# A new order for the start-up of a fused attention and recurrence kernel, and extra products in its last tiles

### Which function is being tuned?

```python
def _norm(x):
    return jnp.sqrt(jnp.sum(x * x, axis=-1, keepdims=True)).clip(EPS)      # EPS = 1e-07
def logmap0(x):
    n = _norm(x)
    return jnp.arctanh(jnp.clip(n, EPS, MAX_TANH_ARG)) * x / n             # MAX_TANH_ARG = 1 - 1e-05
def expmap0(v):
    n = _norm(v)
    return jnp.tanh(n) * v / n
def mobius_add(x, y):
    x2, y2, xy = (jnp.sum(t, -1, keepdims=True) for t in (x * x, y * y, x * y))
    return ((1 + 2 * xy + y2) * x + (1 - x2) * y) / (1 + 2 * xy + x2 * y2).clip(EPS)
def plin(x, w, b):
    return expmap0(logmap0(x) @ w + b)

def block(x, t_emb, ...):                              # x (2, 1024, 256), 16 heads of 16, FF 1024
    ada = t_emb @ w_ada + b_ada
    sh_msa, sc_msa, g_msa, sh_mlp, sc_mlp, g_mlp = jnp.split(ada, 6, axis=-1)
    residual = x
    xm = expmap0(layer_norm(logmap0(x)) * (1 + sc_msa) + sh_msa)
    q, k, v = (_to_heads(plin(xm, w, b)) for w, b in ((w_q, b_q), (w_k, b_k), (w_v, b_v)))
    qt, kt, vt = (logmap0(q), logmap0(k), logmap0(v))
    attn = jax.nn.softmax(jnp.einsum('bhqd,bhkd->bhqk', qt, kt) / math.sqrt(HD), axis=-1)
    out_h = expmap0(jnp.einsum('bhqk,bhkd->bhqd', attn, vt))
    attn_out = plin(_from_heads(out_h), w_o, b_o)
    x = mobius_add(residual, expmap0(g_msa * logmap0(attn_out)))
    xm = expmap0(layer_norm(logmap0(x)) * (1 + sc_mlp) + sh_mlp)
    ff = plin(plin(xm, w_f1, b_f1), w_f2, b_f2)
    return mobius_add(x, expmap0(g_mlp * logmap0(ff)))

def rnn(x, h0, Wx, Wh, b):                             # 1024 steps, one after the other
    xW = jnp.einsum('ntd,dh->nth', x, Wx) + b
    def step(prev_h, xw_t):
        next_h = jnp.tanh(xw_t + prev_h @ Wh)
        return (next_h, next_h)
    ...

x = x + block(x, cond[:, None, :], ...)
x = x + rnn(x, cond, Wx, Wh, b)
```

### What was edited?

Five things change. (1) The preparation's order: the first load takes six tiles of the input in place of four, the normalisation of tiles 4 to 15 moves from ScalarE to GpSimd, both stack transposes of pair 0 are done in its own turn, tile 0's query is finished a pair later, and the chunks of tile 0's attention are spread anew over the pairs. A part of the modulation weights is loaded from another queue. (2) The first steps of tile 1's query chain (`Q1` to `Q3`) are done in the preparation, and in the slots ahead of step 0 the attention of tile 1 has slot tables of its own (`FIRST_UNIT_AT`, `FIRST_EXP_AT`, `FIRST_CHUNK_AT`). (3) Tile 0's post stage begins ahead of the walk. (4) The inverse square root on VectorE has two refining rounds of three and four operations in place of three of three. (5) In tile 13 from slot 42 and in tile 14, two fill products of 384 columns stand in each slot, except where the slot has a product or transpose of the post stage (`HEAVY`).

```diff
@@ -48,8 +48,8 @@
 PAIRS = TILES // 2
 
 
-CHUNKS = {2: (0,), 3: (1,), 4: (2, 3), 5: (4,), 6: (5,), 7: (6,)}
-FIRST = 4
+CHUNKS = {2: (0,), 3: (1,), 4: (2,), 5: (3,), 6: (4, 5), 7: (6,)}
+FIRST = 6
 
 
 def pairs(eng, step):
@@ -80,9 +80,17 @@
 
     if t < TOK - LEAD and n + 2 >= 1 and live(n + 2):
         att(n + 2, t + LEAD)
-    if n + 3 >= 2 and live(n + 3):
+    if n + 3 >= 3 and live(n + 3):
         query(n + 3, t + LEAD)
-    if t >= TOK - LEAD + Q1[0] and live(n + 3):
+    if n == -2 and t >= TOK - LEAD:
+        for at in FIRST_QUERY.get(t + LEAD - TOK, ()):
+            query(2, at)
+        for at in STACK_1.get(t + LEAD - TOK, ()):
+            att(1, at)
+    if n == -1:
+        for at in STACK_2.get(t + LEAD, ()):
+            att(2, at)
+    if t >= TOK - LEAD + (Q1[0], UNIT_AT[0], 0)[max(0, -n)] and live(n + 3):
         att(n + 3, t + LEAD - TOK)
     if live(n + 1):
         post(n + 1, t + LEAD)
@@ -170,10 +178,30 @@
 FILL_1 = (2, 3, 5, 6, 12, 13, 15, 16, 18, 19, 20, 22, 23, 26, 27, 36, 46, 47, 48, 51, 52, 53, 54, 55, 58, 59, 63)
 FILL_2 = ()
 EARLY_FILL = (25,)
-
-SCORE_UNITS = {at: [u for u, x in enumerate(UNIT_AT) if x == at] for at in UNIT_AT}
-EXPS = {at: [u for u, x in enumerate(EXP_AT) if x == at] for at in EXP_AT}
-OUTPUT_CHUNKS = {at: [k for k, x in enumerate(CHUNK_AT) if x == at] for at in CHUNK_AT}
+TAIL = 42
+HEAVY = {Z_TURN, T2_TURN, *WO, *F1, *Y1_TURN, *F2, *O_TURN}
+
+FIRST_UNIT_AT = (4, 4, 4, 4, 5, 8, 12, 12, 18, 18, 18, 21, 21, 21, 21, 22, 22, 22, 24, 24, 24, 27, 29, 31, 32, 32, 32,
+                 32, 36, 37, 38, 40)
+FIRST_EXP_AT = (10, 10, 10, 10, 10, 10, 12, 18, 20, 22, 22, 22, 24, 24, 24, 28, 28, 28, 28, 28, 29, 29, 29, 34, 34,
+                35, 35, 35, 37, 37, 37, 43)
+FIRST_CHUNK_AT = (10, 14, 15, 15, 15, 15, 16, 16, 16, 16, 16, 16, 16, 17, 21, 21, 22, 22, 22, 24, 24, 24, 24, 24, 24,
+                  24, 24, 24, 31, 31, 31, 31, 31, 31, 31, 32, 32, 32, 33, 33, 35, 35, 37, 37, 37, 37, 37, 37, 38, 38,
...
+
+
+def by_slot(table):
+
+    return {at: [k for k, x in enumerate(table) if x == at] for at in table}
+
+
...
+OUTPUT_CHUNKS, FIRST_CHUNKS = by_slot(CHUNK_AT), by_slot(FIRST_CHUNK_AT)
+
 
...
@@ -182,6 +210,8 @@
         return []
     if n + (t >= TOK - LEAD) >= TILES - 1:
         return [3, 3]
+    if n + (t >= TAIL) >= TILES - 2:
+        return [] if t + LEAD in HEAVY else [3, 3]
     return [2] if t in FILL_2 else [1] if t in FILL_1 else []
 
 
@@ -200,7 +230,9 @@
 RHO = BETA_H / BETA_N
 ONE_BITS = float(127 << 23)
 LOG_STEP = 0.5 * math.log(2.0) * 2.0 ** -23
-MAGIC = float(0x5F3759DF)
+MAGIC = float(0x5F1FFFF9)
+FIRST_A, FIRST_B = 0.703952253, 0.703952253 * 2.38924456
+CUBIC = math.sqrt(0.375)
 
 
 def build(nc, x, cond, w_q, b_q, w_k, b_k, w_v, b_v, w_o, b_o, w_f1, b_f1, w_f2, b_f2, w_ada, b_ada,
...
@@ -364,13 +396,15 @@
                         sp.dma_start(wkv[:, :, n * D:(n + 1) * D],
                                      w.rearrange("(c p) n -> p c n", p=P)).then_inc(s["wkv_in"], 16)
             sp.dma_start(wq[:], w_q.rearrange("(c p) n -> p c n", p=P)).then_inc(s["wq_in"], 16)
+            for c in range(DC):
+                sp.dma_start(wada[c][:, 2 * D:6 * D], w_ada[c * P:(c + 1) * P, 2 * D:6 * D]).then_inc(s["ada_in"], 16)
             for dst, w in ((wo, w_o), (wx, w_x)):
                 sp.dma_start(dst[:], w.rearrange("(c p) n -> p c n", p=P)).then_inc(s["w_in"], 16)
             whv = w_h.rearrange("(j c p) n -> j p c n", c=2, p=32)
             for j in range(QUAD):
                 sp.dma_start(wh[32 * j:32 * j + 32, :, :], whv[j]).then_inc(s["w_in"], 16)
...
@@ -488,9 +525,21 @@
                     g.tensor_scalar(inverse[:, H:H + 1], inverse[:, H:H + 1], RHO * RADIUS, RHO, ALU.mult, ALU.min)\
                         .then_inc(s["qf_g"], 1)
 
+            def normal(m, e):
+
+                i = 2 * m + e
+                pool.wait_ge(s["t1_pe"], i - 1)
+                g.tensor_scalar(xn[:, e, :], x_all[:, i, :], alpha_all[:, i:i + 1], beta_all[:, i:i + 1],
+                                ALU.mult, ALU.add).then_inc(s["xn_g"], 1)
+
             def prepare(m, left):
+                if m > 1 and left == 2:
+                    for e in range(2):
+                        normal(m + 2, e)
                 if left:
                     clips(m + 1)
+                if m == 1:
+                    logs_b(1, FIRST, TILES - FIRST)
                 restart()
                 pool.wait_ge(s["fac_v"], m + 1)
                 for e in range(2):
@@ -501,14 +550,14 @@
                             link(vm)
                     vm.then_inc(s["v_g"], 1)
                     pool.wait_ge(s["v_g"], 2 * m + e + 1)
-                if m == 0:
-                    query(0, Q_FACTOR)
-                    query(1, Q_FACTOR)
-
-            logs(0, 0, FIRST)
+                if m in (0, 2):
+                    query(m // 2, Q_FACTOR)
+
+            logs_a(0, 0, FIRST)
+            logs_b(0, 0, FIRST)
             restart()
             clips(0)
-            logs(1, FIRST, TILES - FIRST)
+            logs_a(1, FIRST, TILES - FIRST)
             restart()
             pairs(pool, prepare)
             restart()
...
@@ -699,38 +746,47 @@
                     .then_inc(s[done], 1)
 
             def prepare(m, left):
+                if m:
+                    if left:
+                        modulated(m + 1)
+                        norms(m + 1)
+                    kev(m - 1, 1)
+                if m == 2:
+                    att(0, Q2)
+                ks = [(kc, u) for kc in CHUNKS.get(m, ()) for u in range(4)]
+                if m and left:
+                    sums(m + 1)
+                stacked(m, 0, 0)
+                stacked(m, 1, 0)
+                stacked(m, 0, 1)
+                stacked(m, 1, 1)
+                if m == 0:
+                    logs(1, FIRST, TILES - FIRST)
+                if m == 2:
+                    for at in QE:
+                        att(0, at)
                 if left:
-                    modulated(m + 1)
-                    norms(m + 1)
-                if m:
-                    kev(m - 1, 1)
+                    squares(m + 1, 0)
+                if m == 0:
+                    query(0, Q_SQUARE)
+                if ks:
+                    first_exp(*ks[0])
+                if left:
+                    squares(m + 1, 1)
                 if m == 0:
                     query(1, Q_SQUARE)
-                stacked(m, 0, 0)
-                if left:
-                    sums(m + 1)
-                stacked(m, 1, 0)
-                stacked(m, 0, 1)
-                if left == 2:
-                    normal(m + 2, 0)
-                stacked(m, 1, 1)
-                if left == 2:
-                    normal(m + 2, 1)
-                if m == 1:
-                    for at in sorted(set(Q1)):
-                        att(0, at)
-                ks = [(kc, u) for kc in CHUNKS.get(m, ()) for u in range(4)]
-                for e in range(2):
-                    if left:
-                        squares(m + 1, e)
-                    if ks:
-                        first_exp(*ks[e])
-                if m == 1:
-                    att(0, Q2)
+                if ks:
+                    first_exp(*ks[1])
                 kev(m, 0)
                 if m == 1:
-                    for at in QE:
+                    for at in Q1:
                         att(0, at)
+                if m < 2:
+                    for e in range(2):
+                        normal(m + 2, e)
+                if m == PAIRS - 1:
+                    for at in Q1:
+                        att(1, at)
                 for kc, u in ks[2:]:
                     first_exp(kc, u)
...
@@ -884,6 +939,8 @@
             kev(PAIRS - 1, 1)
             for u in range(4):
                 first_exp(KC - 1, u)
+            att(1, Q2)
+            o_copy(0)
             walk(act, slot)
 
...
@@ -965,10 +1026,13 @@
 
                 link(v.tensor_scalar(bits, x_.bitcast(I32), 1, None, ALU.logical_shift_right))
                 link(v.tensor_scalar(y_.bitcast(I32), bits, -1.0, MAGIC, ALU.mult, ALU.add))
-                for _ in range(3):
-                    link(v.scalar_tensor_tensor(t_, y_, -0.5, y_, ALU.mult, ALU.mult))
-                    link(v.tensor_tensor(t_, t_, x_, ALU.mult))
-                    link(v.scalar_tensor_tensor(y_, t_, 1.5, y_, ALU.add, ALU.mult))
+                link(v.scalar_tensor_tensor(t_, y_, -FIRST_A, y_, ALU.mult, ALU.mult))
+                link(v.tensor_tensor(t_, t_, x_, ALU.mult))
+                link(v.scalar_tensor_tensor(y_, t_, FIRST_B, y_, ALU.add, ALU.mult))
+                link(v.scalar_tensor_tensor(t_, y_, CUBIC, y_, ALU.mult, ALU.mult))
+                link(v.tensor_tensor(t_, t_, x_, ALU.mult))
+                link(v.scalar_tensor_tensor(t_, t_, -1.25 / CUBIC, t_, ALU.add, ALU.mult))
+                link(v.scalar_tensor_tensor(y_, t_, 1.875, y_, ALU.add, ALU.mult))
 
             N = 2 * H
...
+
```

(189 more changed lines are left out.)

31 lines of the change are left out of this document (17 added, 14 removed).

### What did one profiled run look like?

How to read it: one execution, slowest core, us unless ns; L and a number is a source line. 1 busy time by engine, 2 the same in 40 slices (tenths; PEclk the granted TensorE clock), 3 DMA queues, 4 the chain that set the end, 5 groups by cost and what they waited for, 6 DMA issues and landing times.

```text
span 1284.0 us, 76830 instructions
## 1 busy us (share of the span) xinstructions
PE 1131.6 (88%) x35075; PEld 740.3 (58%) x35075; DVE 616.2 (48%) x2423; ACT 663.2 (52%) x2211; POOL 403.2 (31%) x1104
## 2 busy tenths in 40 slices
PE   6788788999999999999999999999999998977787
PEld 3455555666666666666656565656565656544333
DVE  4787324454545454545454444445454535343332
ACT  2688655555555555555555555555454545422211
POOL 4632143333232324242424242323232323122200
PEclk9899688999999999999999999999999999966999
DMA  7200000000000000000000000000000000000000
GB/s 186 83 1 3 6 3 11 5 17 5 10 11 10 11 10 11 10 11 10 11 10 11 8 13 7 15 7 14 5 17 5 16 5 17 4 8 9 5 9 6
DMA packets 16185, 19.77 MB, mean 15 GB/s; under 512 B 3570, under 2 KB 14962, under 8 KB 15860
## 3 DMA queue, kind: packets, MB, share of 16 engines
q1 hardware_dynamic: 13824, 12.59, 3.5%
q10 hardware_dynamic: 2036, 2.27, 0.7%
HBM read 10.66 MB, written 2.10 MB: 10 GB/s over the span
## 4 chain that ended last, share of the span: by engine, by line
PE 59%; DVE 18%; ACT 12%; issue 7%; POOL 2%; DVEq 0%; POOLq 0%; ACTq 0%
PE bank L1542 32%; DVE bank L1223 13%; ACT hist L871 9%; PE bank L1423 6%; PE bank L1454 6%; PE bank L1472 6%; PE bank L1294 2%; PE bank L1300 1%; PE bank L1558 1%; PE bank L1531 1%; PE bank L1325 1%; ACT qT L782 1%; PE bank L1306 1%; DVE work L1168 0%; POOL nq L427 0%
## 5 line engine op out<-in xcount | busy, mean ns | idle before, releaser
L1223 DVE STREAM_TRANSPOSE bank<-bank 128x64 f32<-128x64 f32 x1024 | 271.4, 265 | 563.9 <-PE bank L1542 559.9
L1542 PE MATMUL bank<-wh,hist 128*16 128x64 f32 x16384 | 441.1, 225 | 90.3 <-ACT hist L871 62.3
L871 ACT ACTIVATE hist<-bank 128x4 f32<-128x4 f32 x1024 | 178.3, 174 | 534.8 <-DVE bank L1223 533.7
L1542 PEld LDWEIGHTS bank<-wh,hist 128*16 128x16 f32 x16384 | 258.9, 97 | 325.9 <-ACT hist L871 299.1
L1472 PE MATMUL bank<-qT,kT 96*128 96x64 bf16 x3840 | 200.5, 196 | 14.8 <-ACT spare_buf L794 4.3
L794 ACT ACTIVATE xp_buf<-bank 128x512 f32<-128x512 f32 x320 | 189.3, 593 | 4.8 <-PE bank L1472 4.7
L1472 PEld LDWEIGHTS bank<-qT,kT 96*128 96x128 bf16 x3840 | 142.6, 99 | 76.5 <-ACT xp_buf L794 17.1
L1423 PE MATMUL bank<-wf,work 128*32 128x256 f32 x2048 | 161.6, 385 | 0.5 <-issue 0.5
L1454 PE MATMUL bank<-xp_buf,vals 128*17 128x64 f32 x5120 | 143.3, 222 | 2.7 <-issue 2.6
L427 POOL TENSOR_TENSOR scal<-scal,halves 128x1 f32<-128x1 f32 (+2 forms) x180 | 106.0, 589 | 100.9 <-ACT work L815 45.3
L1306 PE MATMUL bank<-ident_bf 128*128 128x128 bf16 (+3 forms) x543 | 126.8, 258 | 0.0
(11 more groups left out here) (227 smaller groups left out, 1306.3 us busy)
## 6 DMA issues: line engine op xcount, KB each, us to landing
wf<-in_L_cond_w_f_dram SPq DMA_DIRECT2D x2, 1024.0 KB, 6.2
work<-in_x_dram SPq DMA_DIRECT2D x32, 64.0 KB, 2.2
work<-work SPq DMA_DIRECT2D x16, 128.0 KB, 2.1
out_dram<-work SPq DMA_DIRECT2D x64, 32.0 KB, 1.6
xp_buf<-in_x_dram SPq DMA_DIRECT2D x2, 768.0 KB, 17.6
wf<-in_L_cond_w_ada_dram ACTq DMA_DIRECT2D x2, 512.0 KB
xp_buf<-in_x_dram SPq DMA_DIRECT2D x2, 256.0 KB, 4.1
wf<-in_L_cond_w_ada_dram ACTq DMA_DIRECT2D x2, 256.0 KB
```

The source lines that it names most:

```text
L871: a.activation(hist[:, :, ROWS * (t + 1):ROWS * (t + 1) + B], z[:, 64:128].rearrange("p (c r) -> p c r", c=2)[:, :, B * m:B * m + B], ACT. ...
L1223: v.transpose(z[:, 64:128], z[:, 0:64]).then_inc(s["tr_v"], 1)
L1542: mm = t_.matmul(z[32 * j:32 * j + ROWS, 0:64], hist[:, c, base:base + ROWS], wh[:, c, 64 * j:64 * j + 64], start=False, stop=(c == 1 and ...
```

### How fast was the old version?

| | before |
|---|---|
| median time of three runs | 1280.72 us (1279.97 to 1280.88) |
| time of the profiled execution | 1285.81 us |
| its span in the trace | 1284.0 us |
| busy share of TensorE (matmul), VectorE, ScalarE, GpSimd | 88%, 48%, 52%, 31% |
| mean granted TensorE clock, as a share of full speed | 0.959 |

### Did it help?

Change in run time: -0.62%.

The changed kernel took 1272.31 us (median of four runs, 1270.18 to 1274.58), the kernel before in the same comparison 1280.35 us. The ratio is 0.9938, 95% interval 0.9918 to 0.9958: faster by 8.0 us, where 28.7 us had been forecast. 1272.31 us lies above the stated range.

What follows compares the result with a forecast made beforehand. Serial step chains stay nearly untouched; ScalarE limits the preparation, mutual waiting the stretch to step 0, the low clock the last tiles: 1280.7 - 6 - 14 - 8.5 = 1252 us, 8 times in 10 between 1236 and 1268.

Steps and rivals of the forecast that it cites:

- The tail: Tiles 13 and 14: fills that hold the clock bring 7.6 to 10.1 us over 53.9 steps; 8.5 us taken.
- The post stage of tile 0: Before step 0: tile 0's post stage and tile 1's attention wait behind each other; filling the waits takes off 14 us.
- The 6 us for the preparation: Preparation, limited by ScalarE: about 3 us from normalisations, some 5 more from reordering, about 2 lost to extra tiles.
- two normalisations less on ScalarE in four pairs: Preparation: two normalisations of 0.39 us leave ScalarE in each of four pairs, about 3 us.
- The strongest way to the other side: Before step 0: denser tile 1 attention delays tile 0's post stage, step 0 14 us later, 1286 us; chance of slower 0.07.

Runs made afterwards that it cites:

- The start-up by itself: The changed kernel without the two lines that add fill products in tiles 13 and 14, against the kernel before: 1274.45 us, ratio 0.9931.

### Why was the prediction wrong?

**The tail was right.** The forecast took 8.5 us off tiles 13 and 14, because fill products would keep TensorE's clock up. With the fill products alone the kernel took 1272.79 us against 1282.08, ratio 0.9928. In the trace of the changed kernel the steps of these tiles took 131.2 us in place of 139.9, and where the clock had been lowest 1.014 us a step at a granted clock of 1.00 in place of 1.187 at 0.66 and 0.59.

**The post stage of tile 0 was mis-sized, and this is the step that failed.** The forecast said that ahead of step 0 "the chain alternates between tile 0's post stage and tile 1's attention, each waiting behind the other in program order", and took 14 us off a stretch of 67 us. In the profiled execution that stretch, from the last exponential of the preparation to step 0, went from 68.0 to 61.7 us, and in a repeat to 60.7: 6 to 7 us. Of these, 5.2 and 5.4 us are tile 1's query stack, which left the place between that exponential and the copy of tile 0's attention output. From the copy on, where the waits were to be filled, 61.4 us became 60.4 and 59.5.

That chain is for the most part bound by the latency of small operations that wait for each other on GpSimd, VectorE and ScalarE. Three parts without any product took 8.7, 10.1 and 9.2 us before and 8.8, 10.2 and 9.2 after. With seven eighths of tile 1's attention left out, the stretch from copy to step 0 was 61.4 us, no shorter, and the three parts kept their lengths; the granted clock was lower in that run, at a price of some 1.9 us in one product stretch. With about 2.4 us of scalar operations left out of each residual addition, each of those two parts shrank by 2.4 us; of these 4.8 us, 2.2 were lost again where the chain met exponentials and products of tile 1, so the attention lies close behind it. Low busy shares of all engines were read as waits that a better order could fill. For 28 of the 61 us they were the chain's own latency.

At the products the order did matter. The output projection came 2.3 us sooner behind the scaled attention output, with half as many matmuls in that stretch, and the first feed-forward product 2.2 us sooner, at a granted clock of 1.00 in place of 0.62. Most of it was given back in front of them: the squares that follow the copy now stand behind the square of tile 2's query on ScalarE, which idled 2.70 us for that query, and copy to squares takes 4.2 us in place of 1.8, squares to scaled output 5.1 in place of 4.2.

**The 6 us for the preparation are not shown to come from its order.** Its last exponential came 0.9 us later than before in the profiled execution and 6.9 us earlier in a repeat of the same program. The forecast named no clock here, but most of this goes with the clock that the 64 key and value products met: they took 36.3 us before, 37.0 and 31.1 after. Their time taken off, the preparation ends after 104.6 to 105.8 us with the old order (two executions) and 104.1 to 105.9 with the new one (six). That the slow products were fewer in five of these six may be the new order's doing or chance; no run decides it. The reason given, two normalisations less on ScalarE in four pairs (those of tiles 8 to 15; tiles 4 to 7 stay on ScalarE, unlike what the section on the change says), carried little. Such an operation held ScalarE for 0.49 us from start to start, not 0.39, but in a pair at full clock the period went only from 10.76 to 10.57 us. ScalarE waited 0.58 us in it where it had waited 0.29, which is a part of what is missing.

**The outcome.** The tail is the main cause of the measured 8.0 us: 9.2 us by itself (interval 5.8 to 12.7). The start-up by itself brought 8.8 us by the ratio (5.0 to 12.6), not 20, and this is why the time lies above the forecast. Of the start-up's own parts (the preparation's order, the early query, the shorter inverse square root) none was run alone. In a second comparison the whole change brought 13.9 us by the medians. What stays open is why the first comparison gave less. The one execution of it that has a trace lost in two places. Five of eight product groups met a low clock, and step 0 started at 204.7 us; in the repeat it was one of eight, and 195.9 us. And the steps of tiles 0 and 1 took 138.0 us, in the repeat 131.9 and before 132.8; 4.0 us of that are pauses of TensorE for which the trace shows no cause. Whether the untraced executions did the same isn't known. Nor is it shown what makes a group slow: a run with added products of zeros in the preparation still had two slow groups and took 1270.09 us.

The strongest way to the other side that the forecast named, attention delaying the post stage, did not occur: with the attention cut, the stretch was no shorter.

### What carries over to other kernels?

Low busy shares on every engine can mean a chain of short dependent operations, and then a new order of other work brings little: add up the operations between two points of the chain and see whether the sum changes when the other work is taken away. Clock products pay where the steps are a bare chain and TensorE idles inside them; that gain can be forecast from two stretches of one trace. One traced execution of a start-up with many short waits is not the median: compare it with the timed runs before its differences are explained.

### What did the runs show of the hardware?

The same program started step 0 at 204.7 us and at 195.9 us, and the granted clock of its product groups is the largest difference found between the two ahead of step 0 (37.0 and 31.1 us for the same 64 products). The Trainium skill, "TensorE: Matmul & The Clock Gate", Part 1, says that how many matmuls run at the low clock varies from run to run of one kernel; the traces agree, with five and one slow groups of eight. The page tells it of a kernel's start; these groups ran up to 90 us into it.

A VectorE operation on one element per partition took 0.15 to 0.16 us here and one on 256 elements 0.42 us, so a 256th of the elements cost more than a third of the time. The Trainium skill, "VectorE: DVE Perf Modes", the section on the TRN2 errata, says that operations from SBUF pay a fixed cost per instruction; the trace agrees.
